# Bias tables from mean products and by halves, the causal mask on TensorE, and the experts' input split in the merge

## The diff under test

Four functions change. In the bias tables the variance of the first norm, whose input is a straight line in the distance, is worked out from three mean products of the weights and offsets instead of from squares of the whole input; the row scale is laid on the diagonal of an identity by VectorE and spread by one product with a matrix of ones for every 512 columns; the steps go by halves of 512 distances, and the layers are taken in turn. In the second attention the mask is a third product, of a scaled identity and a triangular matrix, added into the scores of every row's last 128 columns; VectorE waits for the load of its own row. The merge ahead of the experts also transposes and splits each finished row tile and splits the experts' weights, and the experts' stage begins with the router's small products and the first gate and up products, with the logits behind the first expert.

```diff
+                for n, pair in enumerate(((W0, W0), (W0, B0), (B0, B0))):
+                    last = v.tensor_tensor(squares[:, l, n, :], weights_of(l, pair[0]), weights_of(l, pair[1]), ALU.mult)
+            last.then_inc(squares_made, 1)
...
-                last = v.tensor_scalar(dist[l][:, :], dist_i[:, :], shift_sb[:, l:l + 1], None, ALU.add)
+                v.tensor_scalar(place[l][:, :], place_i[:, :], shift_sb[:, l:l + 1], None, ALU.add)
...
+            link(v.tensor_reduce(moments[:, :], var_ps[0][:, 0:NL * 3 * KD].rearrange("p (n k) -> p n k", k=KD), AX_X, ALU.add))
+            ww, wb, bb = (moments[:, :].rearrange("p (l n) -> p l n", n=3)[:, :, n] for n in range(3))
+            link(v.tensor_scalar(top[:, :], ww, 1e-30, None, ALU.max))
+            link(v.reciprocal(near[:, :], top[:, :]))
+            link(v.tensor_tensor(near[:, :], wb, near[:, :], ALU.mult))
+            link(v.tensor_tensor(rest[:, :], wb, near[:, :], ALU.mult))
+            link(v.tensor_tensor(rest[:, :], bb, rest[:, :], ALU.subtract))
+            link(v.tensor_scalar(rest[:, :], rest[:, :], 0.0, EPS, ALU.max, ALU.add))
+            for l in range(NL):
+                last = v.tensor_scalar(place[l][:, :], place[l][:, :], near[:, l:l + 1], None, ALU.add)
             link(last)
...
+            for l in range(NL):
+                v.scalar_tensor_tensor(out=spot_var[l][:, :], in0=place[l][:, :], scalar=top[:, l:l + 1], in1=place[l][:, :],
+                                       op0=ALU.mult, op1=ALU.mult).then_inc(spots_made, 1)
...
+                link(last)
+            def second(l, c):
+                v.wait_ge(hidden, l * NC + c + 1)
                 for k in range(KD):
-                    last = v.tensor_scalar(x[l][:, k, :], h_ps[:, k, :], centered[:, l * NV + B1, k:k + 1], None, ALU.add)
+                    last = v.tensor_scalar(x[l][:, k, halves[c]], h_ps[:, k, halves[c]], centered[:, l * NV + B1, k:k + 1],
+                                           None, ALU.add)
                 last.then_inc(x_made, 1)
...
-                v.reciprocal(std[l][:, :], std[l][:, :]).then_inc(scale_made, 1)
+                link(v.reciprocal(std[l][:, :], std[l][:, :]))
+                for c in range(NC):
+                    per = Q // NC
+                    v.tensor_tensor(rows[l][:, halves[c]].rearrange("p (q n) -> p q n", n=P), repeat(ident[:, :], per),
+                                    spread(std[l][:, c * per:(c + 1) * per], P), ALU.mult).then_inc(rows_made, 1)
...
+                for c in range(NC):
+                    v.wait_ge(scale_spread, n * NC + c + 1)
+                    v.tensor_tensor(x[l][:, :, halves[c]], x[l][:, :, halves[c]], repeat(scale_ps[:, halves[c]], KD),
+                                    ALU.mult).then_inc(normed, 1)
...
+            v.wait_ge(zeroed, 2)
+            v.tensor_copy(keep["ident16"][:, :], ident[:, :])
+            first(0)
+            invert(0)
+            center_w1(0)
+            norm(0)
+            link(v.tensor_scalar(dist[1][:, :], dist_i[:, :], shift_sb[:, 1:2], None, ALU.add))
+            first(1)
+            invert(1)
+            center_w1(1)
+            norm(1)
             for l in range(NL):
-                first(l)
-            for l in range(NL):
-                add_squares(l)
-            for l in range(NL):
-                center_w1(l)
...
+                v.memset(table[l][:, 0:PAST[l]], BIG)
+            second(0, 0)
             v.wait_ge(x_in, 16)
             for t in range(NT):
                 v.bn_stats(keep["stat"][:, t, :], keep["X"][:, t, :])
-            second(0)
-            for l in range(1, NL):
-                second(l)
-                add_squares(NL + l - 1)
-            add_squares(2 * NL - 1)
+            second(0, 1)
+            add_squares(0, 0)
+            second(1, 0)
+            add_squares(0, 1)
+            second(1, 1)
+            add_squares(1, 0)
+            invert(2)
+            add_squares(1, 1)
+            norm(2)
+            invert(3)
+            norm(3)
...
+            def first_root_of(l):
+                a.wait_ge(spots_made, l + 1)
+                a.activation(std[l][:, :], spot_var[l][:, :], ACT.Sqrt, bias=rest[:, l:l + 1]).then_inc(std_made, 1)
...
+            for l in range(NL):
+                first_root_of(l)
+            silu(0)
+            silu(1)
+            square(0, 0)
+            square(0, 1)
+            square(1, 0)
+            second_root_of(0)
+            square(1, 1)
+            second_root_of(1)
+            silu(2)
+            silu(3)
...
+                for c in range(NC):
+                    pe.wait_ge(rows_made, n * NC + c + 1)
+                    wait(pe, normed, (n - 1) * NC + c + 1)
+                    pe.matmul(scale_ps[:, halves[c]], part_ones[:, :], rows[l][:, halves[c]], start=True, stop=True).then_inc(scale_spread, 1)
...
+                    for k in range(KD):
+                        last = pe.matmul(h_ps[:, m, halves[c]], w1s[l][:, k, m * P:(m + 1) * P], act[l][:, k, halves[c]],
+                                         start=k == 0, stop=k == KD - 1)
...
+            pe.wait_ge(squares_made, 1)
+            pe.matmul(var_ps[0][:, 0:NL * 3 * KD], part_mean[:, :], squares[:, :, :, :].rearrange("p l n k -> p (l n k)"),
+                      start=True, stop=True).then_inc(moments_made, 1)
+            spread_scale(0)
+            product(0, 0)
+            spread_scale(1)
+            product(0, 1)
+            product(1, 0)
+            variance(0, 0)
+            product(1, 1)
+            variance(0, 1)
+            variance(1, 0)
+            spread_scale(2)
+            variance(1, 1)
+            spread_scale(3)
             for l in range(NL):
                 bias(l)
...
+                pool.memset(later[:, :], 0.0).then_inc(later_made, 1)
+                pool.wait_ge(later_made, 1)
+                pool.affine_select(out=later[:, :], in_=later[:, :], compare_op=ALU.is_ge, fill=-MASK, base=0,
+                                   pattern=[[-1, P]], channel_multiplier=1).then_inc(later_made, 1)
...
+                a.wait_ge(later_made, 2)
+                a.activation(keep["later16"][:, :], later[:, :], ACT.Copy)
+                a.activation(keep["ident_mask"][:, :], ident[:, :], ACT.Copy, scale=MASK)
...
                     w = min(ONE_BANK, n - c)
                     pe.matmul(out[:, c:c + w], q1[b][:, r * P:(r + 1) * P],
                               K1[:, keys + c:keys + c + w], start=True, stop=False)
+                    if not cosine and c + w == n:
+                        pe.matmul(out[:, n - P:n], keep["ident_mask"][:, :], keep["later16"][:, :], start=False, stop=False)
                     last = pe.matmul(out[:, c:c + w], q2[b][:, r * P:(r + 1) * P],
                                      K2[:, keys + c:keys + c + w], start=False, stop=True)
...
+                        wait(v, bias_in[buf][0], (u // 2 + 1) * 16)
...
+                if not cosine:
+                    wait(v, bias_in[buf][p], (u // 2 + 1) * 16)
...
-            def mask_bias(u, masked):
-                buf = u % 2
-                wait(pool, bias_in[buf], (u // 2 + 1) * 16 * RQ)
-                for r in order:
-                    at = (r * (r + 1) // 2 + r) * P
-                    tile = bias_sb[buf][:, at:at + P]
-                    pool.affine_select(out=tile, in_=tile, compare_op=ALU.is_ge, fill=masked, base=0,
-                                       pattern=[[-1, P]], channel_multiplier=1).then_inc(bias_masked[buf], 1)
...
+            if experts_follow is not None:
+                for m in range(MT):
+                    pool.wait_ge(w_hi_made, m + 1)
+                    pool.tensor_tensor(split["w_lo"][:, m, :, :, :], w_raw[:, m, :, :, :],
+                                       split["w_hi"][:, m, :, :, :].bitcast(F32), ALU.subtract).then_inc(w_split, 1)
...
+            def turn_x(t):
+                wait(pe, added, t + 1)
+                wait(pe, x_split, t - 1)
+                for k in range(KD):
+                    last = pe.transpose(x_ps[:, t % 2, k * P:(k + 1) * P], X[:, t, k * P:(k + 1) * P], ident[:, :])
+                last.then_inc(x_turned, 1)
...
-            pipelined(pe, tiles, [(turn, 1), (products, 0)])
+            pipelined(pe, tiles, [(turn, 1), (products, 0)] + ([(turn_x, -2)] if experts_follow is not None else []))
...
+            def high_of_x(t):
+                a.wait_ge(x_turned, t + 1)
+                a.activation(split["xT_hi"][:, :, at(t, P)], x_ps[:, t % 2, 0:KD * P].rearrange("p (k n) -> p k n", k=KD),
+                             ACT.Copy).then_inc(x_taken, 1)
+            def high_of_weights(t):
+                if t == 0:
+                    a.wait_ge(weights_in, 16 * (4 * KD + 2))
+                for m in range(t * MT // tiles, (t + 1) * MT // tiles):
+                    a.activation(split["w_hi"][:, m, :, :, :], w_raw[:, m, :, :, :], ACT.Copy).then_inc(w_hi_made, 1)
+            if experts_follow is not None:
```

(91 more changed lines are left out.)

221 lines of the change are left out of this document (86 added, 135 removed).

## The computation

```python
def rel_pos_bias(n, w0, b0, g0, w1, b1, g1, w2, b2, dtype):   # L0 and L3
    pos = jnp.arange(-n + 1, n, dtype=dtype)[:, None]
    h = jax.nn.silu(ln(pos @ w0 + b0, g0))
    h = jax.nn.silu(ln(h @ w1 + b1, g1))
    h = h @ w2 + b2
...
sim = sim + bias                                              # L2: 16 heads
sim = jnp.where(causal_mask, neg, sim)
sim = jnp.where(mask_p[:, None, None, :], sim, neg)
attn = softmax(sim)
...
out = ln(out @ Wout, g_out)                                   # then x = x + out
...
logits = (x @ wt.T + g @ wg.T) / 2                            # L1: 8 experts, two of them per row
gp = leaky(einsum('th,ehm->etm', x, w_gate)); up = einsum('th,ehm->etm', x, w_up)
y_all = einsum('etm,emh->eth', gp * up, w_down)               # and two shared experts for every row
```

## Where the time went without the edit

| | before |
|---|---|
| median of 3 runs | 938.71 us (935.16 to 942.8) |
| profiled execution: time, span of its slowest core | 937.96 us, 936.2 us |
| busy: TensorE matmul, VectorE, ScalarE, GpSimd | 809.0, 712.6, 589.3, 281.3 us |

### One profiled run, no edit

The page is one execution under the profiler, slowest core; times in us unless marked ns, Lnnn a source line. Parts: engine busy times, 40 slices in busy tenths (PEclk is TensorE's granted clock), DMA queues, the critical chain, the costliest instruction groups (busy, mean ns, idle before and its releaser), DMA issues. The chain is left out here.

```text
span 936.2 us, 21759 instructions; the slowest of 8 cores (916.8 to 936.2 us)
## 1 busy us (share of the span) xinstructions
PE 809.0 (86%) x8034; PEld 626.1 (67%) x8034; DVE 712.6 (76%) x1560; ACT 589.3 (63%) x1267; POOL 281.3 (30%) x568
## 2 busy tenths in 40 slices
PE   5876995999999998789997989899999977757995
PEld 4354453878888878758886457677777777534774
DVE  4443786989999995856686459899999969565994
ACT  3243576999999993322102349899999942345992
POOL 2700000134444330047300013455554535001551
PEclk9866886899999997989998979999999999868998
DMA  4002023436733200100003548688878320116340
GB/s 126 1 0 54 15 75 91 131 83 138 176 81 92 76 9 1 37 21 1 0 1 102 165 128 263 193 236 229 230 229 223 114 55 1 46 45 160 138 132 12
DMA packets 75818, 91.44 MB, mean 98 GB/s; under 512 B 31620, under 2 KB 53024, under 8 KB 75712
## 3 DMA queue, kind: packets, MB, share of 16 engines
q1 hardware_dynamic: 74672, 89.00, 34.4%
q10 hardware_dynamic: 1040, 1.05, 0.5%
HBM read 79.89 MB, written 9.35 MB: 95 GB/s over the span
## 5 line engine op out<-in xcount | busy, mean ns | idle before, releaser
L1203 DVE CUSTOM_DVE_ANT_0 L2a_prob<-L2a_s_ps,L_bias,NS 128x512 f32<-128x512 f32 (+7 forms) x128 | 101.5, 811 | 14.8 <-POOL L_bias L1283 11.7
L1241 ACT ACTIVATE L2a_prob<-L2a_prob,L2a_ext 128x512 f32<-128x512 f32 (+7 forms) x128 | 98.5, 771 | 14.7 <-DVE L2a_ext L1203 14.7
L1203 DVE CUSTOM_DVE_ANT_0 L0a_prob<-L0a_s_ps,L_bias,NS 128x512 f32<-128x512 f32 (+7 forms) x128 | 101.5, 811 | 5.5 <-PE L0a_s_ps L1140 5.4
L1152 PE MATMUL L0a_t_ps<-ident,L0a_prob 128*128 128x128 f32 x576 | 102.6, 284 | 0.5 <-ACT L0a_prob L1241 0.5
L1152 PE MATMUL L2a_t_ps<-ident,L2a_prob 128*128 128x128 f32 x576 | 101.4, 282 | 0.5 <-ACT L2a_prob L1241 0.5
L1241 ACT ACTIVATE L0a_prob<-L0a_prob,L0a_ext 128x512 f32<-128x512 f32 (+7 forms) x128 | 98.6, 772 | 4.4 <-DVE L0a_ext L1203 4.3
L1212 DVE SCALAR_TENSOR_TENSOR L0a_pT_lo<-L0a_t_ps,L0a_pT_hi 128x512 f16<-128x512 f32 x144 | 94.9, 685 | 3.7 <-ACT L0a_pT_hi L1250 3.6
L1212 DVE SCALAR_TENSOR_TENSOR L2a_pT_lo<-L2a_t_ps,L2a_pT_hi 128x512 f16<-128x512 f32 x144 | 94.8, 685 | 2.5 <-ACT L2a_pT_hi L1250 2.3
L1250 ACT ACTIVATE L0a_pT_hi<-L0a_t_ps 128x512 f16<-128x512 f32 x144 | 82.4, 589 | 3.7 <-PE L0a_t_ps L1152 2.6
L1250 ACT ACTIVATE L2a_pT_hi<-L2a_t_ps 128x512 f16<-128x512 f32 x144 | 81.8, 586 | 2.7 <-PE L2a_t_ps L1152 1.9
L1168 PE MATMUL L2a_o_ps<-V,L2a_pT_hi 128*128 128x64 f16 x576 | 65.8, 193 | 8.6 <-DVE L2a_pT_lo L1212 6.8
(11 more groups left out here) (465 smaller groups left out, 2423.6 us busy)
## 6 DMA issues: line engine op xcount, KB each, us to landing
L_bias<-table SPq DMA_DIRECT2D x32, 512.0 KB, 4.9
L_bias<-in_fside_16xSxS SPq DMA_DIRECT2D x16, 512.0 KB, 7.4
L_first_q<-qT SPq DMA_DIRECT2D x28, 256.0 KB, 3.5
L_bias<-in_fside_16xSxS SPq DMA_DIRECT2D x16, 448.0 KB, 6.4
L_bias<-in_fside_16xSxS SPq DMA_DIRECT2D x16, 384.0 KB, 8.3
qT<-O SPq DMA_DIRECT2D x10, 512.0 KB, 3.8
L_bias<-in_fside_16xSxS SPq DMA_DIRECT2D x16, 320.0 KB, 5.1
L_bias<-in_fside_16xSxS SPq DMA_DIRECT2D x16, 256.0 KB, 4.9
```

Of the source, the lines that this page charges most:

```text
L1152: last = pe.transpose(t_ps[bank][:, j * P:(j + 1) * P], prob[u % 2][:, i * P:(i + 1) * P], ident[:, :])
L1203: v.tensor_tensor_reduce(out=prob[par][:, at:at + n], in0=score_tile(p), in1=src, scale=unscale, scalar=NS[:, u, r:r + 1], op0=ALU.add, op ...
L1241: a.activation(prob[par][:, at:at + n], prob[par][:, at:at + n], ACT.Exp, bias=ext[par][:, r:r + 1], scale=-1.0, accum_out=rsum[u % 3][:, ...
```

## Timing with the edit

Faster: a run takes 2.8% less time than it did.

| | before | after |
|---|---|---|
| median | 938.82 us (10 runs) | 907.75 us (10 runs, 905.27 to 909.83) |
| profiled execution: time, slowest core's span, median core's span | 937.96, 936.2, 924.1 us | 905.15, 903.4, 900.1 us |

The ratio is 0.9716, with a 95% interval of 0.9677 to 0.9755. In the profiled executions the span of the median core fell by 24.0 us and that of the slowest by 32.8: in that of before, cores 6 and 7 had a granted clock (the share of TensorE's full speed that the chip allowed) of 0.913 and 0.917 against 0.931 to 0.942 on the others, and the span of core 6 was 12.1 us longer than the median.

What follows compares the result with a forecast made beforehand. VectorE was taken as the bound in both attentions, and the three places as lying one after another, so savings add: minus 17, 7 and 3, 938.7 - 27 = 912 us, range 899 to 926.

Steps and rivals of the forecast that it cites:

- Tables: Bias tables: shorter first norm, wide spreading of the row scale and overlapping halves end them near 59 us, not 76: minus 17.
- a chain of tiny VectorE operations: First norm of the bias tables: replaces the squares and 32 variance matmuls (6.99 us), put at 4 us.
- Mask: Second attention: VectorE's score pass idles 14.8 us, 11.7 for GpSimd's mask; 128 added TensorE products should fit: minus 7.
- Merge and experts: Merge ahead of the experts and experts' start: moved work saves about 4 and some 5, gives back 6: minus 3.
- the late weight splits: Experts' stage: a weight split behind the exponential waits until 415.88 us; moving such splits saves some 5 us.
- a longer tail: Merge: together with TensorE's and VectorE's additions to every merge tile, it gives back 6 us.
- The way to the other side: TensorE bounds the attention, 128 products cost 13 us, merge loses 10, tables gain only 10: near 952 us; slower, chance 0.02.

## Review

### Why the prediction was right and wrong

**What made the kernel faster.** The bias tables took 14.6 us less (78.2 to 63.6, medians of the eight cores) and the second attention 9.4 us less (207.4 to 198.0). Their sum, 24.0, equals the fall of the median core's span (924.1 to 900.1 us). The merge and the experts, the third place of the change, cost 2.9 us; small differences elsewhere, the first projection's -1.3 and the last layer's -2.8, outweigh that but were not put down to the change. With the merge and the experts as before, and the tables and the mask as after, the kernel took 904.97 us. The slowest core fell by 32.8, further than the median one: in the profiled execution of before, two cores had a lower granted clock (0.913 and 0.917), and one of them was the slowest.

**Right: the time and the place.** The forecast was 912 us in a range of 899 to 926; 907.75 was measured. It had the tables first, the mask second and the merge with the experts as a small rest, and took their savings to add. With the mask's change alone in the kernel before, the second attention took 197.4 us, as it did with all three (198.0), and the kernel 923.5 us in place of 932.19. That the time came so near the forecast is partly luck, as the end of this section shows.

**Tables: direction right, the sum mis-sized.** The forecast took 17 us, from an end at 76 to one at 59; 14.6 were measured. Its 76 was read on core 6, the core of before with the clock of 0.913 (and its row of 8.78 us lacks the last 2 of 16 products; all of them took 9.83). As the median of the cores the last products ended at 71.4 us before and at 57.4 after. So the end came out earlier than forecast, and the saving was too large by its starting point. The forecast named the first norm, which loses 6.99 us of narrow products for a chain of tiny VectorE operations put at 4 us; the chain took 3.7 (core 0). Yet with the squares put back alone, the tables took 66.2 us against 63.6: this part is worth 2.6 us, and the halves, the order of the steps and the wide spreading together 12.0. The wide spreading itself saved TensorE little: as the trace counts, four instructions a layer replace 16, and on the slowest cores the two layers took 5.5 us (3.63 and 1.88) in place of 6.67 in the first norm, and 7.6 (3.78 twice) in place of 6.34 in the second, at a granted clock of 0.50 after and 0.59 before. So most of the 12.0 should lie in the halves and the order, which no run shows by itself.

**Mask: mechanism right, the term too small.** The forecast took 7 us, fewer than the 11.7 that VectorE waited for GpSimd's mask; 9.4 were measured. The added products fitted beside VectorE's work, as forecast: the score pass kept its 101.5 us of busy time, and it got no new wait of their size (idle 5.7 us, 3.9 of it for the scores, as in the unmasked first attention with 4.2). That VectorE is the bound is not shown: from 540 to 720 us of after, within the second attention, TensorE was busy for 176.6 us and VectorE for 175.5 (core 0). With the mask on GpSimd row by row the stage took 203.7 us: 3.7 us went with the wait for a whole head's rows, and 5.7 with the masking on GpSimd.

**The step that failed: "Merge and experts", minus 3.** It measured +2.9. With merge and experts put back alone the two stages took 147.9 us against 150.6. The forecast was a saving of 9 us, 4 at the experts' start and 5 from the late weight splits, less 6 that the added work would cost in the merge. The cost was not set too low: the merge grew by 4.7. The saving is what failed: the experts' stage fell by 1.6. The start did come earlier, by 5.3 us on core 0, but the stretch from the first gate to the fifth grew there by 3.8, from 14.75 to 18.59 us. And from the fifth gate to the ninth, the splits had held nothing up: in both kernels each gate waits for TensorE's products, and they follow one another at 2.80 us before and 2.71 after. Two gates on core 0, before and then after:

```profile
414.31 0.60 ACT L1625 ACTIVATE L_gate_act<-L_pg 128x512 f32<-128x512 f32 x1 [1.68 <-PE L_pu L1534]
...
417.11 0.60 ACT L1625 ACTIVATE L_gate_act<-L_pg 128x512 f32<-128x512 f32 x1 [1.68 <-PE L_pu L1534]
```

```profile
404.68 0.60 ACT L1706 ACTIVATE L_gate_act<-L_pg 128x512 f32<-128x512 f32 x1 [2.12 <-PE L_pu L1634]
...
407.39 0.60 ACT L1706 ACTIVATE L_gate_act<-L_pg 128x512 f32<-128x512 f32 x1 [2.12 <-PE L_pu L1634]
```

The forecast counted work engine by engine. What it left out is what GpSimd's work does to VectorE beside it, twice:

- In the merge, GpSimd's weight split runs while VectorE scales and adds with two inputs in SBUF. These operations took up to 1.40 us in place of 0.42. With GpSimd's part of the split moved out of the merge, all of them took 0.42 to 0.43 us and the merge 37.2 us in place of 40.4. So 3.2 of the merge's 4.7 us were this; the other 1.5 are left for the added transposes and splits, which the forecast, with a longer tail, had put at 6.
- In the experts, the first gate did come earlier, 9.6 us behind the merge's last operation in place of 14.9 (core 0). But the exponential of the ranking came 11.63 us behind the first gate in place of 8.19. The logits and the ranking now come one expert later, and GpSimd's preparation of the next projection fell on the ranking: a cast took 0.89 us in place of 0.20, and the operation behind it 0.81 in place of 0.23. On the other cores the cast or another operation of VectorE at this place was lengthened. With the preparation held back until the routing was done, the two took 0.20 and 0.23 us again, and the experts 107.5 us in place of 110.2.

The Trainium skill, page "SBUF — State Buffer", section "Who interferes with whom", states that a VectorE instruction with two SBUF inputs contends with a GpSimd instruction that reads SBUF, and that whichever comes second is blocked until the first is done. The trace agrees in the merge: the addition of 1.40 us that began at 347.62 ended at 349.02, just behind GpSimd's pair of operations, which began at 346.03 and ended at 348.74. It does not agree everywhere. In the bias tables of after, an addition of VectorE with two SBUF inputs took its usual 0.68 us in the middle of a GpSimd operation of 2.84 us with one tensor input (core 0):

```profile
35.48 2.84 POOL L163 TENSOR_SCALAR Wq<-Wq,gcol 128x1024 f32<-128x1024 f32 x1
...
36.76 0.68 DVE L406 TENSOR_TENSOR tables_act<-tables_act 128x512 f32<-128x512 f32 x1
```

The same addition took 2.83 us beside the GpSimd operation that followed, which has two tensor inputs. The long holds told here were beside such operations.

If both collisions could be avoided at once, the merge would take 37.2 us and the experts 107.5, together 144.7, 3 less than before, which is the saving that was forecast: an estimate from two runs. One core shows this time: with the low halves of the weights made in the experts, the merge and the experts took 144.7 us on core 4, where the routing's operations fell beside a GpSimd operation with one tensor input, and 151.8 to 152.1 on the other seven. On these the routing was slowed, an operation of 0.22 us took 1.93 (core 0), and the median of the experts rose to 114.8. With the preparation held back, half of the 2.7 us came back as a longer second projection (47.1 us in place of 45.7). The two runs took 909.09 and 906.89 us, within 1.4 us of the 907.75 of the change; on different occasions, such whole times do not tell the three apart.

**The way to the other side did not come.** It had TensorE as the bound of the attention and 13 us lost to 128 products. The second attention became shorter by 9.4 us, and the first, whose products did not change, kept its 194 us. The errors of the three terms, 2.4 too much for the tables, 2.4 too little for the mask and a wrong sign of 5.9 in the third, partly cancel; they leave the three places at 21.1 us together (14.6 + 9.4 - 2.9) where 27 was forecast. The time came out below the forecast all the same, as the slowest core fell by 8.8 us more than the median one, which nothing in the forecast foresaw; against the 932.19 and 931.35 us that the kernel before took on the later occasions, the fall is 24.4 and 23.6.

### What to carry to other kernels

Before work is moved to an idle GpSimd, look at what VectorE does at that moment: beside operations with two SBUF inputs, or small ones in a chain that others wait for, VectorE pays for it, here 3.2 us in one stage and 2.7 in the next. A pass that waits for another engine's edit of its input gains more from folding the edit into a product it has to wait for anyway (9.4 us) than from a finer wait (3.7). In a serial stage, price the arithmetic that is saved separately from the reordering that lets engines overlap: here an arithmetic short cut that started the first wide product 6.5 us earlier was worth 2.6 of 14.6 us in the end. And before work is priced as a saving, look whether the instructions behind it waited for it: the gates waited for TensorE and not for the splits.

### What the runs showed of the hardware

- A VectorE cast of 128x64, with one input, was slowed as well, not only operations with two inputs: it took 0.89 to 1.07 us beside GpSimd's operations on four cores of after, and 0.20 on all eight with GpSimd's work held back.
- Which GpSimd operation runs beside it mattered to a VectorE addition with two SBUF inputs: a 128x512 addition in the bias tables took 0.67 to 0.86 us inside a GpSimd operation with one tensor input, and up to 2.84 beside one with two (all traces with the tables by halves).
- The second attention took 198.0 us with the 128 added products of TensorE, and 203.7 and 207.4 with GpSimd's mask in their place. No run leaves the mask out, so what the products cost by themselves was not measured; the first attention, which has no such mask, took 194.1.
- The experts' first products ran at TensorE's lower level. The windows view, core 0 of after (start and end, length, busy us and instructions of TensorE, its weight loads, VectorE, ScalarE and GpSimd, granted clock, DMA share, GB/s):

```profile
374.00:378.00 4.00, 4.00 (x10) 2.64 (x10) 0.00 (x0) 0.19 (x1) 0.00 (x0) 0.50 0.67 177
```

A granted clock of 0.50 is the level of 1.2 GHz, so the first expert's products, which were brought forward to the stage's start, ran slowly there, at 0.63 us each. On core 0 of before the granted clock was 0.58 from 390 to 394 us, with the logits running in it at 0.63 us each and the first expert's products behind them at 0.40. So the new order changed which products run slowly at the stage's start, and not that some do.
